# Attention over chosen windows: who selects keys and values, and who divides the probabilities

### What does this kernel compute?

```python
q_win = qw.mean((2, 3)); k_win = kvw[..., :QK].mean((2, 3))
logits = jnp.einsum('bpc,bqc->bpq', q_win * SCALE, k_win)
_, idx = jax.lax.top_k(logits, TOPK)                       # TOPK = 4 of 49 windows
kv_sel = jax.vmap(lambda t, i: t[i])(kv_pix, idx)          # the selection
k_sel = kv_sel[..., :QK].reshape(B, P2, TOPK * W2, HEADS, HD_Q)
v_sel = kv_sel[..., QK:].reshape(B, P2, TOPK * W2, HEADS, HD_V)
att = jnp.einsum('bpqhd,bpkhd->bphqk', q_pix * SCALE, k_sel)
att = jax.nn.softmax(att, axis=-1)                         # the division
o = jnp.einsum('bphqk,bpkhd->bpqhd', att, v_sel)
# o and a depthwise 5x5 convolution of the values go through a projection, a residual, a norm and an MLP
```

### What was edited?

The four selections of a window become four transfers from `kv` to `kvsel` within the buffer, issued by SyncE, which reads the same indices from `chosen`. They count up a semaphore for each of the seven places in a row (`s_sel[v]`, 16 for each transfer, so 64 for each window), and PE waits for that. GpSimd does nothing in this layer after its memsets. The division of the probabilities moves from VectorE, which still inverts the sums, to ScalarE, behind its copy of the turned values, as two operations `Copy` with a scale per partition.

```diff
--- before.py
+++ after.py
@@ -858,12 +858,11 @@
         bank = [p_scores[:, k // 2, k % 2] for k in range(4)] + [ps(f"bank{k}", [C, 512]) for k in range(4, 8)]
 
         names = ("const zero log log2 posed tapped diag load padfree pad conv x1 mean dev sq var std rn y kv kcopy vcopy vpad ysum qkm qkmc logit lcopy "
-                 "top topidx issue sel issue_pe q qc qrow s vt vtc nb exp rec pn pt ptc pv oc lepe lepe2 qb wo x2 mean2 dev2 sq2 var2 std2 rn2 z "
+                 "top topidx issue issue_pe q qc qrow s vt vtc nb exp rec pn pt ptc pv oc lepe lepe2 qb wo x2 mean2 dev2 sq2 var2 std2 rn2 z "
                  "m1 gelu m2 fin stored chosen").split()
         S = {n: sem(n) for n in names}
+        s_sel = [sem(f"sel{v}") for v in range(NWIN)]
         block = ctx.enter_context(nc.Block())
-
-
 
         def buf(odd, v):
             return (odd + v) % 2
@@ -914,6 +913,19 @@
 
                 sp.wait_ge(S["topidx"], at(b + 1))
                 sp.dma_start(chosen[:].rearrange("o (w k) -> o w k", k=TOPK), top_at[:, 0:TOPK]).then_inc(S["chosen"], 16)
+                sp.wait_ge(S["chosen"], 16 * b + 16)
+                sp.wait_ge(S["kcopy"], at(NCK * (b + 1)))
+                sp.wait_ge(S["vcopy"], at(NCK * (b + 1)))
+
+                def row(r, odd, first, last):
+                    for v in range(NWIN):
+                        sp.wait_ge(S["vt"], at(b * NW + r * NWIN + v - 1))
+                        sp.sem_inc(S["issue"], 1)
+                        for k in range(TOPK):
+                            src = sp.value_load(chosen[0:1, bass.ds(r * (NWIN * TOPK) + (v * TOPK + k), 1)], min_val=0, max_val=NW - 1)
+                            sp.dma_start(kvsel[:, buf(odd, v), :, k, :], kv[:, bass.ds(src, 1), :, :].rearrange("c o t p -> c (o t) p")).then_inc(s_sel[v], 16)
+
+                each_row(sp, row)
                 sp.wait_ge(S["fin"], at(NCK * (b + 1)))
                 sp.dma_start(out_img[bass.ds(b, 1)].rearrange("o c n -> (o c) n"), oimg[:]).then_inc(S["stored"], 16)
 
@@ -927,25 +939,7 @@
             pool.memset(vpad[:], 0.0).then_inc(S["zero"], 1)
             pool.memset(padded[:], 0.0).then_inc(S["zero"], 1)
             pool.memset(eps[:], LN_EPS).then_inc(S["zero"], 1)
-            pool.sem_inc(S["sel"], START)
             pool.sem_inc(S["stored"], START)
-            with pool.Fori(0, B) as b:
-                pool.wait_ge(S["chosen"], 16 * b + 16)
-                pool.wait_ge(S["vcopy"], at(NCK * (b + 1)))
-                pool.sem_inc(S["issue"], 1)
-
-                def row(r, odd, first, last):
-                    for v in range(NWIN):
-                        n = b * NW + r * NWIN + v
-
-                        pool.wait_ge(S["vt"], at(n - 1))
-                        pool.sem_inc(S["issue"], 1)
-                        for k in range(TOPK):
-                            src = pool.value_load(chosen[0:1, bass.ds(r * (NWIN * TOPK) + (v * TOPK + k), 1)], min_val=0, max_val=NW - 1)
-                            copy = pool.tensor_copy(kvsel[:, buf(odd, v), :, k, :], kv[:, bass.ds(src, 1), :, :].rearrange("c o t p -> c (o t) p"))
-                        copy.then_inc(S["sel"], 1)
-
-                each_row(pool, row)
 
         @block.tensor
         def _(pe):
@@ -1000,8 +994,8 @@
                     pe.wait_ge(S["qc"], at(NCK * b + c - 1))
                 pe.matmul(bank[4 + c % 2][:, 0:CPX], wqkv[:, 0:C], y[:, NWIN * c:NWIN * (c + 1), :], start=True, stop=True).then_inc(S["q"], 1)
 
-            def scores(n, i, odd, v):
-                pe.wait_ge(S["sel"], at(n + 1))
+            def scores(n, i, odd, v, row):
+                pe.wait_ge(s_sel[v], 64 * row + 64)
                 pe.wait_ge(S["exp"], at(n - 1))
                 pe.sem_inc(S["issue_pe"], 1)
                 for h in range(HEADS):
@@ -1128,7 +1122,7 @@
                         n = b * NW + r * NWIN + v
                         if v == 0:
                             pe.wait_ge(S["qrow"], at(NCK * b + r + 1))
-                        scores(n, buf(odd, v), odd, v)
+                        scores(n, buf(odd, v), odd, v, NCK * b + r)
                         if not first or v >= 2:
                             weigh_values(n - 2, buf(odd, v))
                         turn_values(n, buf(odd, v))
@@ -1163,7 +1157,7 @@
 
         @block.vector
         def _(dve):
-            for n in ("posed tapped x1 dev rn y vpad ysum qkmc lcopy top topidx nb rec pn oc x2 dev2 rn2 z fin".split()):
+            for n in ("posed tapped x1 dev rn y vpad ysum qkmc lcopy top topidx nb rec oc x2 dev2 rn2 z fin".split()):
                 dve.sem_inc(S[n], START)
             dve.wait_ge(S["const"], 144)
             for k in range(9):
@@ -1229,13 +1223,10 @@
                 dve.tensor_reduce(nmax[:, i, :], p_scores[:, i, :, 0:TOPK * WPX], AX.X, ALU.max,
                                   negate=True).then_inc(S["nb"], 1)
 
-            def normalise(n, i):
+            def invert(n, i):
                 dve.wait_ge(S["exp"], at(n + 1))
+                dve.wait_ge(S["pn"], at(n - 1))
                 dve.reciprocal(inv[:, i, :], tot[:, i, :]).then_inc(S["rec"], 1)
-                dve.wait_ge(S["rec"], at(n + 1))
-                for g in range(2):
-                    last = dve.tensor_scalar(prob[:, i, g, :], prob[:, i, g, :], inv[:, i, g:g + 1], None, ALU.mult)
-                last.then_inc(S["pn"], 1)
 
             def sums(r):
                 return oimg[:, bass.ds(r * CPX, CPX)].rearrange("c (r w) -> c r w", w=W)
@@ -1323,7 +1314,7 @@
                         elif not first:
                             outputs(n - 2, r - 1, v - 2 + NWIN, DVE_TAPS * (NCK * b + r))
                         tap(b, r, done, v)
-                        normalise(n, buf(odd, v))
+                        invert(n, buf(odd, v))
                         for k in range(done + 1, end):
                             tap(b, r, k, v)
                     if last:
@@ -1346,7 +1337,7 @@
 
         @block.scalar
         def _(act):
-            for n in ("sq std log log2 kcopy vcopy qc qrow vtc exp ptc sq2 std2 gelu padfree".split()):
+            for n in ("sq std log log2 kcopy vcopy qc qrow vtc exp pn ptc sq2 std2 gelu padfree".split()):
                 act.sem_inc(S[n], START)
             act.wait_ge(S["zero"], 3)
             act.wait_ge(S["qb"], 1)
@@ -1392,6 +1383,13 @@
                     last = act.activation(prob[:, i, g, :], p_scores[:, i, g, 0:TOPK * WPX], ACT.Exp,
                                           bias=nmax[:, i, g:g + 1], accum_out=tot[:, i, g:g + 1])
                 last.then_inc(S["exp"], 1)
+
+            def normalise(n, i):
+                act.wait_ge(S["rec"], at(n + 1))
+                act.sem_inc(S["issue"], 1)
+                for g in range(2):
+                    last = act.activation(prob[:, i, g, :], prob[:, i, g, :], ACT.Copy, scale=inv[:, i, g:g + 1])
+                last.then_inc(S["pn"], 1)
 
             def turned_values(n, i):
                 act.wait_ge(S["vt"], at(n + 1))
@@ -1458,6 +1456,7 @@
                             copy_probs(n - 1, buf(odd, v + 1))
                         exponent(n, buf(odd, v))
                         turned_values(n, buf(odd, v))
+                        normalise(n, buf(odd, v))
                         if v == 3 and not last:
                             queries_of_row(b, r + 1, 1 - odd)
 
```

### What did one profiled run look like?

The page is one execution under the profiler, slowest core; times in us unless marked ns, Lnnn a source line. Parts: engine busy times, 40 slices in busy tenths (PEclk is TensorE's granted clock), DMA queues, the critical chain, the costliest instruction groups (busy, mean ns, idle before and its releaser), DMA issues. The chain is left out here.

```text
span 10541.9 us, 190652 instructions
## 1 busy us (share of the span) xinstructions
PE 8147.6 (77%) x50752; PEld 4899.8 (46%) x50752; DVE 7486.8 (71%) x17415; ACT 4096.0 (39%) x9503; POOL 4754.9 (45%) x6705
## 2 busy tenths in 40 slices
PE   8888888888888888885577777777777777766783
PEld 4444444444444444443355555555555555554331
DVE  7766777777666777773677777777777777775664
ACT  4444444544444445442233333232323333222445
POOL 2222222222222222222777777777777777772000
PEclk9999999999999999997788888888888888877886
DMA  0000000000000000003777777777777777773105
GB/s 17 14 14 14 14 14 14 1 14 14 14 14 13 14 14 2 14 8 107 237 242 238 243 239 234 240 241 242 241 239 239 239 242 243 233 221 113 72 0 195
DMA packets 373866, 1254.47 MB, mean 119 GB/s; under 512 B 69400, under 2 KB 70936, under 8 KB 358424
## 3 DMA queue, kind: packets, MB, share of 16 engines
q0 software_dynamic: 284672, 950.76, 30.6%
q1 hardware_dynamic: 85640, 265.63, 6.6%
q10 hardware_dynamic: 2448, 25.69, 0.7%
HBM read 1055.68 MB, written 186.12 MB: 118 GB/s over the span
## 5 line engine op out<-in xcount | busy, mean ns | idle before, releaser
L286 POOL DMA_INDIRECT sa_got<-scratch_table,sa_idx x3456 | 3491.1, 1010 | 1156.0 <-issue 976.5
L945 POOL COPY at_kvsel<-at_kv 128x128 f32 x3136 | 1161.0, 371 | 3579.0 <-issue 3242.8
L361 DVE SCALAR_TENSOR_TENSOR sa_got<-sa_got,sa_frac 128x256 f32<-128x256 f32 x3456 | 1467.8, 479 | 837.7 <-DMA sa_got<-scratch_table,sa_idx 746.7
L533 PE MATMUL sa_p_turn<-sa_ident,sa_smp 128*128 128x128 f32 x3536 | 727.3, 324 | 1054.9 <-DVE sa_smp L367 996.0
L689 ACT ACTIVATE sa_samp<-sa_p_turn 128x384 f32<-128x384 f32 (+1 forms) x1200 | 578.8, 486 | 1992.4 <-PE sa_p_turn L533 1990.2
L1260 DVE SCALAR_TENSOR_TENSOR at_oimg<-at_vpad,at_taps,at_oimg (+1 forms) x1584 | 1090.6, 689 | 114.1 <-DVE at_oimg L1248 67.5
L533 PEld LDWEIGHTS sa_p_turn<-sa_ident,sa_smp 128*128 128x128 f32 x3536 | 481.0, 166 | 1276.8 <-issue 1258.5
L367 DVE SCALAR_TENSOR_TENSOR sa_smp<-sa_got,sa_frac 128x128 f32<-128x128 f32 x3456 | 1012.6, 348 | 40.9
L541 PE MATMUL sa_p_conv<-sa_samp,sa_wdcn 128*128 128x256 f32 x3744 | 984.2, 415 | 9.4 <-ACT sa_img L697 9.4
L1404 ACT ACTIVATE at_probT<-at_bank 128x512 f32<-128x512 f32 x784 | 468.1, 597 | 1072.0 <-PE at_bank L1025 1072.0
L1047 PE MATMUL at_bank<-at_vpad,at_diag 128*128 (+1 forms) x2016 | 864.3, 543 | 0.0
(11 more groups left out here) (240 smaller groups left out, 13689.6 us busy)
## 6 DMA issues: line engine op xcount, KB each, us to landing
scratch_table<-sa_trow SPq DMA_DIRECT2D x416, 256.0 KB
sa_got<-scratch_table,sa_idx POOLq DMA_INDIRECT x3456
at_flat<-in_x SPq DMA_DIRECT2D x16, 1568.0 KB, 10.3
scratch_after<-at_oimg SPq DMA_DIRECT2D x16, 1568.0 KB, 7.1
sa_shared<-scratch_after SPq DMA_DIRECT2D x16, 1568.0 KB, 9.9
sa_xin<-scratch_after SPq DMA_DIRECT2D x64, 392.0 KB, 5.6
scratch_after<-sa_img ACTq DMA_DIRECT2D x16, 1568.0 KB, 7.6
qu_xin<-scratch_after SPq DMA_DIRECT2D x16, 1568.0 KB, 6.5
```

Of the source, the lines that this page charges most:

```text
L286: pool.indirect_dma_start(out=got[rows, slot, k, :], out_offset=None, in_=tables[j][:, :], in_offset=bass.IndirectOffsetOnAxis(ap=cells[ro ...
L361: last = dve.scalar_tensor_tensor(out=got[rows, slot, k, 0:2 * C], in0=got[rows, slot, k, 2 * C:4 * C], scalar=parts(tap)[:, 0:1], in1=got ...
L533: last = pe.transpose(p_turn[(j + t + g) % 2][:, k * TP:k * TP + m], smp[0:m, g, k, :], ident[0:m, 0:m])
L945: copy = pool.tensor_copy(kvsel[:, buf(odd, v), :, k, :], kv[:, bass.ds(src, 1), :, :].rearrange("c o t p -> c (o t) p"))
```

### How long did it take before?

| | |
|---|---|
| time, median of three runs | 10536.73 us (10533.2 to 10546.32) |
| profiled execution: its own time, its span | 10543.52 us, 10541.9 us |
| busy in the span | PE 8147.6 (77%), VectorE 7486.8 (71%), GpSimd 4754.9 (45%), ScalarE 4096.0 (39%) |
| row stage of the last image, 4580 to 4752 us (172 us): busy | PE 150.12, VectorE 144.45, ScalarE 91.37, GpSimd 71.29; granted clock 0.99 |
| PE waited for GpSimd's selection, in all images | 46.9 us, 64 times |
| SyncE's issue of an image's store (line 918), median of 16 | 363 ns |

### What was predicted before the run?

Three row-stage loops near 3.3 to 3.8 us (ScalarE, SyncE's selections, latency through two buffers) meeting in one order were to give 3.8 us per window, 0.4 more; times 784 windows +314 us, 10850 us, range 10560 to 11400.

### Faster or slower?

Slower: a run takes 17.3% more time than it did.

The changed kernel takes 12357.77 us (12354.35 to 12365.12, three runs), 1.1727 of the time before (95% interval 1.1701 to 1.1754): 1821 us slower, where 314 us were forecast. The 1821 us are 2.32 us for each of the 784 windows.

What follows compares the result with a forecast made beforehand.

Steps and rivals of the forecast that it cites:

- VectorE sets much of the window's pace before, and loses 0.62 us: Row stage: VectorE sets much of the 3.4 us window; without the division its busy time falls from 2.9 to 2.3 us.
- ScalarE's loop becomes 3.6 us: Row stage: ScalarE takes over the division for 0.77 us, 0.9 us of its transpose wait stays, making 3.6 us per window.
- A selection (load an index, work out the address, issue a transfer) costs SyncE 0.8 us: Row stage, SyncE: load 0.29, issue 0.36, register work some 0.15; 0.8 us each, 3.2 for four if the short issue holds.
- The latency loop through two buffers: Row stage: selections 3.2 us, landing about 2, scores to turned values 1.4; 6.6 us for two windows, 3.3 each at best.
- The range to 11400 us: Whole kernel: 10560 to 11400 us around an expected 10850 us; slower was given 0.77.
- The warning in the sum: Row stage: at 0.5 us per issue, four selections take 3.8 us and SyncE alone sets the pace.

### Why the direction was right and the size was not

**What happened.** SyncE's sequencer, whose instructions the profile marks SPq, sets the pace of the row stage. One selection costs it 1.42 us, 0.66 for issuing the transfer and 0.76 for the rest, above all loading an index and working out the address; four make 5.7 us for a window that had taken 3.40. Two runs settle it. With the same bytes in the same number of pieces brought by one load and two transfers per window, the kernel took 10603.16 us; with four transfers to constant addresses and no loads, 10605.26. The change as it stands takes 12357.77, and its trace shows no wait of SyncE for a free buffer in 784 windows, while the run with one load and two transfers shows 747 such waits.

**VectorE sets much of the window's pace before, and loses 0.62 us: half right.** VectorE did lose the division, but with the division alone moved, the kernel took 10632.53 us against 10530.76, and a window went from 3.40 to 3.52 us. The freed time brought no gain together with a longer ScalarE; what it is worth by itself no run shows. PE was busier than VectorE in the row stage before (150.12 of 172 us against 144.45).

**ScalarE's loop becomes 3.6 us: right in size, in part by luck.** It was put together from 0.6 for copying probabilities, 0.94 for exponents, 0.39 for values, 0.77 for the division and 0.9 of wait. The run with the division alone moved shows 0.91 for the division, 0.14 more than forecast, and 0.72 for the wait, 0.18 less; the two misses cancel, and a window takes 3.52 us. In the changed kernel none of it counts: with the division put back on VectorE the time was 12362.46 us.

**A selection (load an index, work out the address, issue a transfer) costs SyncE 0.8 us: wrong, and the failed step.** It was 1.42. Both halves of the term were too small, by about 0.3 us each.

The issue was taken as 0.36 us, from the store of an image, although the list's own issue was there with 0.76. It is 0.62, and 0.66 from one to the next with constant addresses. Its number of pieces does not matter (616 ns with 512 of them, 624 with 256), nor that its address stands in a register (621 ns with a constant one); with one run per partition where there were two the issue is 0.13 us shorter, and the kernel then took 11947.98 us.

The load was taken as 0.29 us and the register work as 0.15. Together, with a share of the steps from window to window, they are 0.76 (1.42 less the 0.66 between issues in the run without loads), and the trace of the kernel before already pointed there. Its GpSimd copies, on its timeline:

```profile
2522.42 0.29 POOL L945 COPY at_kvsel<-at_kv 128x128 f32 x1 [0.46 <-issue]
...
2523.16 0.29 POOL L945 COPY at_kvsel<-at_kv 128x128 f32 x1 [0.45 <-issue]
...
2523.91 0.29 POOL L945 COPY at_kvsel<-at_kv 128x128 f32 x1 [0.45 <-issue]
```

They start every 0.75 us here, and every 0.67 in other rows of windows, while a copy lasts 0.29:

```profile
3505.65 0.29 POOL L945 COPY at_kvsel<-at_kv 128x128 f32 x1 [0.38 <-issue]
3506.32 0.39 POOL L945 COPY at_kvsel<-at_kv 128x128 f32 x1 [0.38 <-issue]
```

I had read the idle 0.46 as the price of the load and the address. The rows of GpSimd's sequencer speak against that:

```profile
L944 POOLq FUSED_REGOPS  x4928: 46/152/185, 86.2 to 4746.2; - x198
...
L944 POOLq SEQ_ASSERT  x3136: 18/18/32, 86.4 to 4746.4; - x196
```

```profile
L945 POOLq FUSED_REGOPS  x3136: 46/46/56, 86.4 to 4746.5; - x196
```

The load's 288 ns, one register instruction of 152, the assertion's 18 and the next line's 46 are 504 ns, more than the idle time of 0.38 to 0.46 us between two copies. With the 4928 register instructions for 3136 loads it is about 0.60, by the medians. A transfer's issue came on top of that: 0.67 to 0.75 and 0.66 make 1.33 to 1.41, against 1.32 measured from transfer to transfer within a window and 1.42 with the steps from window to window. With that sum the forecast would have been 5.3 to 5.6 us per window and about 12040 to 12290 us. That the copies hid in this way is worked out from these rows and distances; no run tests it on GpSimd.

The Trainium skill, DMA: Bandwidth & Descriptors, section "Latency and other measured facts", puts the floor of `tensor_load` at about 600 ns. The trace has the instruction itself at 267 ns on SyncE, below that figure, and the measurement decides here; with its register work and the address, it is 0.76 us.

**The latency loop through two buffers (four selections, landing, scores to turned values: 3.3 us per window): two of its three terms held, but it never closed.** A transfer lands 2.0 us after its issue, and scores to turned values take 1.4 us, both as forecast; the four selections took 5.7 us and not 3.2. With SyncE issuing for 5.7 us without a pause, buffers are always free when it comes to them. With one load and two transfers SyncE does wait for them (891.0 us).

**The range to 11400 us** reached 4.5 us per window, 1.13 for a selection. That held either error alone: the measured issue with the forecast load and register work (0.66 + 0.44) comes to 4.4 us, and the measured load with the forecast issue (0.76 + 0.36) to 4.5. It did not hold both. The warning in the sum, that SyncE alone sets the pace at 3.8 us if an issue takes 0.5, named the right cause at two thirds of its price.

### What carries over to other kernels?

Price a sequencer's work by the distance from one start to the next where it runs without a wait, not by adding up the durations of the instructions that look costly: register work between them can be as long as the load. A copy that is moved from a compute engine to a queue can lose its overlap with the address work: GpSimd's copies of 0.29 us fitted into a pace of 0.67 to 0.75 us, while SyncE's issues of 0.62 came on top of the loads, at a pace of 1.42. With small transfers at run-time addresses, count issues and loads per unit of time before bytes: here 256 KB in four loads and transfers took 5.7 us of issuing, and in one load and two transfers about 2.1, an estimate (0.76 + 2 x 0.66), with the DMA engines less than a third busy in both.

### What did the runs show of the hardware?

- An issue of a transfer within the buffer costs SyncE 0.62 us with several runs per partition, whether it describes 256 or 512 pieces and whether its address is a constant or in a register, and 0.49 with one run (128 pieces). From one issue to the next it is 0.66 us with constant addresses and 0.75 with addresses from registers.
- The Trainium skill, DMA: Bandwidth & Descriptors, section "Issuing engines are not separate DMA queues", says that the sequencer's time to start a transfer "is usually small relative to the DMA itself". Here it is 0.62 against 2.0 us for one transfer. For a window it is 5.7 us of loading and issuing while the DMA share is 0.20, and there that time decides.
- PE's granted clock fell with its idle time: 0.81 in the row stage, where it was busy 184.53 of 283 us, against 0.99 before (150.12 of 172 us) and 1.00 with two transfers per window (148.53 of 174 us). On the timeline of the changed kernel, weight loads of one line take 0.34 us at one moment and 0.19 at another, the lower level of 1.2 GHz and the upper of 2.4. The windows of 1 us around them, by granted clock (the number behind POOL), show 0.50 and 1.00:

```profile
2600.80 0.34 PEld L1041 LDWEIGHTS at_bank<-at_vpad,at_diag 128*128 128x128 f32 x1 [0.41 <-issue]
...
2609.26 0.19 PEld L1041 LDWEIGHTS at_bank<-at_vpad,at_diag 128*128 128x128 f32 x1 [0.19 <-issue]
```

```profile
2600.50:2601.50 1.00, 1.00 (x2) 0.34 (x1) 0.41 (x2) 0.95 (x6) 0.00 (x0) 0.50 0.28 66
2609.00:2610.00 1.00, 1.00 (x4) 0.44 (x3) 0.57 (x1) 0.93 (x3) 0.00 (x0) 1.00 0.25 59
```

  PE's matmuls of the scores rose from 399 to 491 ns on average. As SyncE set the pace, this cost the kernel nothing that can be seen: PE still waited 98.4 us for the transfers.
